# Householder tridiagonalisation on one core: the column in its unit's place, the norm out of the row product

**Profile.** How to read it: one execution, slowest core, us unless ns; L and a number is a source line. 1 busy time by engine, 2 the same in 40 slices (tenths; PEclk the granted TensorE clock), 3 DMA queues, 4 the chain that set the end, 5 groups by cost and what they waited for, 6 DMA issues and landing times.

```text
span 2111.5 us, 26747 instructions
## 1 busy us (share of the span) xinstructions
PE 1474.4 (70%) x5344; PEld 1086.6 (51%) x5344; DVE 1515.7 (72%) x9480; ACT 732.8 (35%) x2122; POOL 192.9 (9%) x855
## 2 busy tenths in 40 slices
PE   4777777777877777776722331157759999999994
PEld 4666666666666666666611320044554554645542
DVE  6887887887887888888889999996564353433435
ACT  2333333333333333333322332251125354354444
POOL 2111111111111111212120000000000000000000
PEclk7555555555555555555555555588879999999997
DMA  4000000000000000000000000000000000000002
GB/s 134 1 1 1 1 1 1 1 1 1 1 1 1 1 1 1 1 1 1 1 1 0 1 1 0 1 0 0 0 0 0 0 0 0 0 0 0 0 0 79
DMA packets 13209, 12.60 MB, mean 6 GB/s; under 512 B 624, under 2 KB 10000, under 8 KB 13072
## 3 DMA queue, kind: packets, MB, share of 16 engines
q1 hardware_dynamic: 13072, 11.23, 1.9%
HBM read 7.03 MB, written 4.19 MB: 5 GB/s over the span
## 4 chain that ended last, share of the span: by engine, by line
DVE 52%; PE 37%; issue 6%; ACT 3%; DVEq 1%; POOL 0%; ACTq 0%; POOLq 0%
PE bank L1042 17%; PE bank L836 8%; DVE rowD L1405 3%; DVE wk L1242 3%; PE bank L795 3%; PE bank L1051 3%; DVE AE L1271 2%; DVE sc L1261 2%; DVE q L1419 2%; DVE xst L1199 2%; DVE sc L1168 2%; DVE sc L1225 2%; PE bank L1025 2%; DVE sc L1288 2%; DVE sc L1256 2%
## 5 line engine op out<-in xcount | busy, mean ns | idle before, releaser
L1042 PE MATMUL bank<-G,WihT 128*128 128x256 f32 (+2 forms) x624 | 293.6, 626 | 16.2 <-DVE G L1829 16.2
L795 PE MATMUL bank<-ident,AE 128*128 128x128 f32 x383 | 148.4, 457 | 208.9 <-DVE AE L1271 200.0
L846 PE MATMUL bank<-AE,yc 128*128 128x2 f32 x764 | 203.7, 359 | 29.4 <-DVE yc L1199 13.3
L592 ACT ACTIVATE v_raw<-I_tile,AE,NB 128x1 f32<-128x1 f32 x382 | 133.7, 381 | 237.0 <-DVE NB L1175 237.0
L846 PEld LDWEIGHTS bank<-AE,yc 128*128 128x128 f32 x764 | 181.8, 318 | 64.0 <-DVE yc L1199 43.9
L836 PEld LDWEIGHTS bank<-AE 128*128 128x128 f32 x764 | 182.5, 319 | 58.9 <-DVE AE L1309 58.9
L1042 PEld LDWEIGHTS bank<-G,WihT 128*128 128x128 f32 x624 | 127.7, 207 | 159.2 <-issue 116.7
L836 PE MATMUL bank<-AE 128*128 128x2 f32 (+31 forms) x764 | 198.7, 382 | 8.6
L585 ACT ACTIVATE sc<-sc 128x1 f32<-128x1 f32 x254 | 51.5, 203 | 431.4 <-DVE sc L1225 431.4
L929 PE MATMUL bank<-dx,pair_bf 128*128 128x448 bf16 (+1 forms) x54 | 26.1, 484 | 219.8 <-DVE dx L1371 219.8
L795 PEld LDWEIGHTS bank<-ident,AE 128*128 128x128 f32 x383 | 60.2, 198 | 230.5 <-DVE AE L1271 221.5
(11 more groups left out here) (469 smaller groups left out, 3031.2 us busy)
## 6 DMA issues: line engine op xcount, KB each, us to landing
out_dram<-xs SPq DMA_DIRECT2D x16, 256.0 KB, 3.2
adj_sb<-in_adj_dram SPq DMA_DIRECT2D x1, 256.0 KB, 2.8
b_bc<-in_L_gnn_b_dram SPq DMA_DIRECT2D x2, 64.0 KB, 2.8
W1s<-in_L_gnn_W_dram SPq DMA_DIRECT2D x1, 64.0 KB, 2.5
W2s<-in_L_gnn_W_dram SPq DMA_DIRECT2D x1, 64.0 KB, 2.3
Wg0s<-in_L_gnn_Wg_dram SPq DMA_DIRECT2D x1, 64.0 KB, 2.2
Wg1s<-in_L_gnn_Wg_dram SPq DMA_DIRECT2D x1, 64.0 KB, 1.9
bg_bc<-in_L_gnn_bg_dram SPq DMA_DIRECT2D x1, 64.0 KB, 3.5
```

What stands on the lines that cost most here:

```text
L592: ins = nc.scalar.activation(v_raw[odd][:, t:t + 1], I_[:, t, lead:lead + 1], ACT.Identity, bias=AE[:, t, here_a(j):here_a(j) + 1], scale=nb)
L795: ins = nc.tensor.transpose(banks[j % 2][:, t * P:(t + 1) * P], AE[:, t, here_a(j):here_a(j) + 1].to_broadcast([P, P]), ident[:])
L846: ins = nc.tensor.matmul(banks[odd][:, N:N + 2], yc[odd][:, 0, t:t + 1].to_broadcast([P, P]), AE[:, t, place:place + 2], start=(t == t0), ...
L1042: ins = nc.tensor.matmul(shaped(banks[4 * s + g_][:, :], shape), WT[which][:, 4 * (wd - 1) + g_, :], rhs, start=start, stop=stop)
```

**Timings so far.**

| | before |
|---|---|
| median of 3 runs | 2115.23 us |
| profiled execution, its own time | 2113.25 us |
| its span | 2111.5 us |
| PE busy | 1474.4 us (70%) |
| DVE busy | 1515.7 us (72%) |
| ACT busy | 732.8 us (35%) |
| granted TensorE clock, 60 to 1000 us | 0.50 |

**Task.**

```python
deg = jnp.sum(A, axis=0) + jnp.sum(A, axis=1) - jnp.diagonal(A)
d_inv_sqrt = jnp.where(deg > 0, jax.lax.rsqrt(deg), 0.0)
L_norm = d_inv_sqrt[:, None] * (jnp.diag(deg) - A) * d_inv_sqrt[None, :]
_, U = jnp.linalg.eigh(L_norm)
agg = jnp.einsum('mn,bnd->bmd', U.T, features)
...
```

**Change tried.** The column no longer lies in `AE` but in `J`, a copy of the identity matrix, in the place of its own unit column (that of tile 1, for the first 128 columns, in an added column `N`). The row comes from a matmul of the column with `J` instead of a transpose, and the same product holds the sum of squares in the column's place. `floor`, `alpha` and the square root are taken from that product; `g` holds the pairs alone. VectorE's order is changed: floor, sign, root and the panel products stand ahead of the pair products. One multiplication (`gain`) is folded into `a_gain`. The next column stands ahead of the pair's scalars in both halves. `ay` goes to another bank.

```diff
+            return J[:, t, N:N + 1] if t == 1 and j < P else J[:, t, j:j + 1]       # a_of(j, t)
...
                 for t in range(t0, T):
-                    ins = nc.tensor.transpose(banks[j % 2][:, t * P:(t + 1) * P],
-                                              AE[:, t, here_a(j):here_a(j) + 1].to_broadcast([P, P]), ident[:])
+                    first, end = (j, P) if t == 0 else (P, N + 1) if t0 == 0 else (j, N)
+                    ins = nc.tensor.matmul(banks[j % 2][:, first:end], a_of(j, t).to_broadcast([P, P]),
+                                           J[:, t, first:end], start=True, stop=True)
                 ins.then_inc(arow_ready, 1)
...
-                    pairs_in = lambda t: swapped(t, i + 1)
-                    out_g = banks[4 + odd][:, 0:2 * (i + 1)]
...
+                        ins = nc.tensor.matmul(banks[4 + odd][:, 0:2 * i], a_of(j, t).to_broadcast([P, P]),
+                                               swapped(t, i), start=(t == t0), stop=(t == T - 1))
...
-                dve.wait_ge(g_ready, n)
-                sigma = banks[4 + odd][:, 2 * i + 1:2 * i + 2]
-                V.tensor_scalar(sc[odd][:, 1:2], sigma, 1e-36, None, ALU.max).then_inc(floor_ready, 1)
...
+                dve.wait_ge(arow_ready, n)
+                if t0 == 0:
+                    V.tensor_scalar(floor, banks[odd][:, j:j + 1], banks[odd][:, N:N + 1], 1e-36, ALU.add,
+                                    ALU.max).then_inc(floor_ready, 1)
+                else:
+                    V.tensor_scalar(floor, banks[odd][:, j:j + 1], 1e-36, None, ALU.max).then_inc(floor_ready, 1)
...
+                if i > 0 and t0 == 0:
+                    panel_product(j, 0)
+                    hh.post(V.tensor_scalar(sign, alpha, 0.0, -0.5, ALU.is_ge, ALU.add))
+                    at_sign = hh.n
+                    panel_product(j, 1)
+                    at_parts = hh.n
+                    hh.wait(at_sign)
+                    hh.post(V.tensor_tensor(half_abs, alpha, sign, ALU.mult))
+                    inverse_root()
+                    hh.wait(hh.n)
+                    both_roots()
+                    at_twice = hh.n
+                    dve.wait_ge(g_ready, j - k)
+                    hh.wait(at_parts)
+                    pairs_product(j, 0)
+                    pairs_product(j, 1)
+                    hh.wait(at_twice)
+                    norm_and_step()
+                    at_h = hh.n
+                    dve.wait_ge(erow_ready, j - k)
+                    lead_product(j, 0)
+                    inverses()
+                    at_inb = hh.n
+                    lead_product(j, 1)
+                elif i > 0:
+                    panel_product(j, 1)
+                    at_parts = hh.n
+                    hh.post(V.tensor_scalar(sign, alpha, 0.0, -0.5, ALU.is_ge, ALU.add))
+                    at_sign = hh.n
+                    inverse_root()
...
-                    hh.post(V.tensor_tensor(gain, rh, inb, ALU.mult))
...
+                hh.post(V.tensor_scalar(a_gain[:, ts], low_a, rh, inb, ALU.mult, ALU.mult))
+                dve.wait_ge(ay_ready, n)
+                hh.post(V.tensor_scalar(vy, y_lead, nb, ay, ALU.mult, ALU.add))
+                live = slice((j + 1) // P, T)
+                dve.wait_ge(v_ready, n)
+                hh.wait(hh.n)
+                V.scalar_tensor_tensor(out=a_cols(j + 1), in0=a_gain[:, live], scalar=vy, in1=z_low[:, live],
+                                       op0=ALU.mult, op1=ALU.subtract).then_inc(a_ready, 1)
+                dve.wait_ge(cl_ready, n)
+                hh(V.tensor_scalar(vc, c_lead, nb, y_lead, ALU.mult, ALU.add))
+                hh(V.tensor_scalar(vp, vc, nb, vy, ALU.mult, ALU.add))
```

More of the change, by code:

```diff
@@ L79, in spectral_lstm_kernel @@
         SPARE = N + 2 * PK
-        AE = sb("AE", [P, T, SPARE + 2])
+        AE = sb("AE", [P, T, SPARE])
         I_tile = sb("I_tile", [P, T, N])
@@ L225, in spectral_lstm_kernel @@
         seq_ = q
+        J = G[:].rearrange("p t n -> p (t n)")[:, 0:T * (N + 2)].rearrange("p (t n) -> p t n", t=T)
         spare = iter(G[:].rearrange("p t n -> p (t n)")[:, i * T * CW:(i + 1) * T * CW] for i in range(8))
@@ L320, in spectral_lstm_kernel @@
         (a_ready, arow_ready, g_ready, erow_ready, y_ready_, c_ready, root_ready, floor_ready, nb_ready, rh_ready, v_ready, vs_ready,
-         p_ready, low_a_ready, low_y_ready, vh_ready, ay_ready, cl_ready, w_ready, hh_link, spare_lead, leads_ready,
+         p_ready, low_a_ready, low_y_ready, vh_ready, ay_ready, cl_ready, w_ready, hh_link, nudge_ready, units_ready,
          ET_ready, ET_saved, update_ready, A_done, V_saved, Vall_zero, alpha_ready, S_ready_, S_saved, SM_ready,
@@ L325, in spectral_lstm_kernel @@
                              "rh_ready, v_ready, vs_ready, p_ready, low_a_ready, low_y_ready, vh_ready, ay_ready, "
-                             "cl_ready, w_ready, hh_link, spare_lead, leads_ready, ET_ready, ET_saved, update_ready, "
+                             "cl_ready, w_ready, hh_link, nudge_ready, units_ready, ET_ready, ET_saved, update_ready, "
                              "A_done, V_saved, Vall_zero, alpha_ready, S_ready_, S_saved, SM_ready, X0_ready, "
@@ L379, in steps_of, with a_of, a_cols @@
             return min(PK, STEPS - k * PK)
-        def here_a(j):
-            return SPARE if j % PK == 0 else N + 2 * (j % PK)
+        def a_of(j, t):
+            return J[:, t, N:N + 1] if t == 1 and j < P else J[:, t, j:j + 1]
+        def a_cols(j):
+            flat = J.rearrange("p t n -> p (t n)")
+            if j < P:
+                return flat[:, j:2 * N + 3:2 * N + 2 - j]
+            return J[:, 1, j:j + 1]
         def swapped(t, n):
@@ L512, in _ @@
             nc.gpsimd.tensor_copy(pair_bf[:], pair[:]).then_inc(consts, 1)
-            nc.gpsimd.tensor_scalar(nudge[:], I_, NUDGE, None, ALU.mult).then_inc(spare_lead, 1)
-            nc.gpsimd.tensor_copy(AE[:, :, SPARE + 1:SPARE + 2], I_[:, :, 1:2]).then_inc(spare_lead, 1)
-            nc.gpsimd.tensor_copy(AE[:, :, N + 3:N + 2 * PK:2], I_[:, :, 2:PK + 1]).then_inc(leads_ready, 1)
+            nc.gpsimd.tensor_scalar(nudge[:], I_, NUDGE, None, ALU.mult).then_inc(nudge_ready, 1)
+            nc.gpsimd.memset(J[:, :, N:N + 2], 0.0).then_inc(units_ready, 1)
+            nc.gpsimd.tensor_copy(J[:, :, 0:N], I_).then_inc(units_ready, 1)
             for j in range(STEPS):
@@ L519, in _ @@
                 pool.wait_ge(a_ready, n)
-                nc.gpsimd.tensor_tensor(a_low[odd][:, ts], AE[:, ts, here_a(j)], below[:, ts, lead],
+                nc.gpsimd.tensor_tensor(a_low[odd][:, ts], a_cols(j), below[:, ts, lead],
                                         ALU.mult).then_inc(low_a_ready, 1)
-                if i == 1 and k + 1 < PANELS:
-                    nc.gpsimd.tensor_copy(AE[:, :, SPARE + 1:SPARE + 2],
-                                          I_[:, :, c0 + PK + 1:c0 + PK + 2]).then_inc(spare_lead, 1)
+                if j == P - 1:
+                    pool.wait_ge(ay_ready, j)
+                    nc.gpsimd.tensor_copy(J[:, 1, N + 1:N + 2], I_[:, 1, P:P + 1]).then_inc(units_ready, 1)
                 pool.wait_ge(y_ready_, n)
@@ L536, in _ @@
                                           AE[:, ts, N:N + 2 * (i + 1):2]).then_inc(V_saved, 1)
[L537 to L541, removed]
             pool.wait_ge(rh_ready, STEPS)
@@ L592, in _ @@
                     ins = nc.scalar.activation(v_raw[odd][:, t:t + 1], I_[:, t, lead:lead + 1], ACT.Identity,
-                                               bias=AE[:, t, here_a(j):here_a(j) + 1], scale=nb)
+                                               bias=a_of(j, t), scale=nb)
                 ins.then_inc(v_ready, 1)
@@ L602, in _ @@
                 act.wait_ge(v_ready, n)
-                act.wait_ge(ay_ready, n)
-                act.wait_ge(low_a_ready, n)
                 if i == 0 and k > 0:
@@ L816, in panel_update @@
                 ins.then_inc(update_ready, 1)
-            pe.wait_ge(spare_lead, 2)
             for j in range(STEPS):
@@ L821, in _ @@
                 lead, t0, tl, n, odd = j + 1, c0 // P, (j + 1) // P, j + 1, j % 2
-                place = here_a(j)
                 column_as_row(j)
[L824 to L828, removed]
+                if i > 0:
                     pe.wait_ge(w_ready, j)
                     pe.wait_ge(vs_ready, j)
-                    if i == 1:
-                        pe.wait_ge(leads_ready, k + 1)
-                    pairs_in = lambda t: swapped(t, i + 1)
-                    out_g = banks[4 + odd][:, 0:2 * (i + 1)]
[L835 to L839, removed]
+                    for t in range(t0, T):
+                        ins = nc.tensor.matmul(banks[4 + odd][:, 0:2 * i], a_of(j, t).to_broadcast([P, P]),
+                                               swapped(t, i), start=(t == t0), stop=(t == T - 1))
+                    ins.then_inc(g_ready, 1)
```

(173 more changed lines are left out.)

**Effect.** Change in run time: +1.4%.

The changed kernel takes 2144.12 us (median of 4 runs, 2143.67 to 2145.10) against 2115.24 us, a ratio of 1.0136 (95% interval 1.0119 to 1.0154): 29 us slower. The forecast was 2073 us, in a range of 2038 to 2103 us.

What follows compares the result with a forecast made beforehand. The prediction took the tridiagonalisation, some 1,000 us of 254 steps in which VectorE hardly rests, as what the change acts on. Savings of 20 us in the first half and 22 us in the second took 2115 to 2073 us, range 2038 to 2103.

Steps and rivals of the forecast that it cites:

- The step that failed, second half: Second half: sending the column out first, with the pair's terms behind it, saves 0.18 us a step, 22 us.
- VectorE's rest of 0.44 us for the row: Second half: 0.77 us of work behind the column covers a row product of about 0.65 us, so this rest goes.
- 0.25 us for scalars in series: Second half, cost per step: the scalars now stand in series, some 0.25 us more.
- 0.12 us for the root: Second half, cost per step: the root from ScalarE may be waited for, some 0.12 us.
- The dearer row's term: First half: the four-pass row takes an estimated 1.17 us against 0.69 for a transpose pair, about 0.48 us more on the path.
- VectorE's rest was to stay at about 0.5 us: First half: VectorE still rests about 0.5 us per step, for the row instead of the pair product.
- The forecast's slower case: Wide row product takes about 1.7 us, weight loads unhidden: first half loses some 50 us, time near 2143; slower overall 0.11.

**Why the forecast was wrong.**

**Main cause.** The kernel became 29 us slower, 27 of it in the second half, where one tile is live. There the change writes the next column first and forms the scalars vc and vp and then w (the second of the pair) in series behind it, so that w starts 0.75 us after the column instead of 0.12; the pair product on TensorE (the column times the pairs) needs w, and the next step's y needs the pair product. That order alone, put into the old kernel with the column's factor formed as in the changed one, made the second half 76 us longer (428.7 to 505.0 us); one of the two scalars moved back ahead of the column took 17 us off the changed kernel's second half (455.3 to 438.4). The other parts of the change gained there, but less: in a step of the trace the way from the column to the end of the pair product grew from 1.02 to 1.64 us, and the way from there to the next column, where floor and root no longer stand, shrank from 2.27 to 1.83 us.

**Not the row, in the second half.** The row by a two-pass matmul is dearer than a transpose. But with transposes put back (and the norm left out) the second half of the changed kernel stayed at 454.8 us: the row ran under the scalars. Only with vc moved ahead as well did the transposes count, 438.4 to 417.0 us: the row, with the floor and the root behind it, lies next beneath the scalars, 0.13 us a step below them. It is why moving vc alone did not bring back the 428.7 us of before.

**The step that failed, second half.** The forecast said that VectorE's rest of 0.44 us for the row would be covered by the pair's scalars and so be saved, together with one multiplication, against 0.25 us for scalars in series and 0.12 us for the root: 0.18 us a step gained, 22 us. The rest was covered, and the time was not saved. For that the column had to come earlier once the scalars stood behind it. It did not: in the old kernel with the new order it started 0.97 us after the reciprocal of `nb`, as in the old order, so the scalars had cost next to nothing ahead of it. But w came later. VectorE's rest was counted as time to be won, while the step runs in a ring, pair product, y, scalars, w, pair product, and whatever fills the rest ahead of w lengthens the ring. In the old kernel with the new order the rest for the row vanished, and a rest of 0.55 us for the pair product appeared. The forecast's terms for the order, 0.44 us of rest saved against 0.25 us of series, are a gain of 0.19 us a step; the order cost 0.61 us a step there.

**The first half.** The forecast was 0.16 us a step gained, 20 us; 3 us were lost. The dearer row's term was right: 0.48 us estimated, 0.50 measured (600.3 to 536.9 us with transposes and the norm left out, 127 steps). For 0.16 us of gain all other parts of the change together had to win 0.64 us; they won 0.47 us (597.0 to 536.9). Why 0.17 us lack stays open. In the forecast's own terms VectorE's rest was to stay at about 0.5 us and came to 0.56, where it was 0.49. The trace points to two more places, neither tested alone. The chain of waits of the changed kernel over one step, 401 to 406 us, now holds a second product of TensorE:

```profile
401.23 1.24 PE bank L797 x4
...
404.08 1.03 PE bank L840 x4
...
405.13 0.29 DVE sc L1300
...
405.52 0.23 DVE G L1304
```

L840 forms from y the scalars that vy (L1300) needs. In the old step VectorE's own work lasted longer than that product, and vy started 0.14 us after the instruction before it (407.57 to 407.71). With part of this work moved ahead of the pair products VectorE is done first and waits: vy starts 0.37 us after it (404.76 to 405.13). And the column now starts 0.39 us after vy (405.13 to 405.52), against 0.31 us before (407.71 to 408.02).

**The way to the other side.** The forecast's slower case gave 2143 us, close to what came, by another way: a row of 1.7 us that costs the first half 50 us while the second keeps 22. The row took 1.23 us, and the loss lies in the other half: the first lost 3 us, the second 27. The number met by chance.

**What to carry to other kernels.**

In a loop whose steps depend on each other, a rest of an engine is a saving only if what fills it isn't on the ring that sets the step: draw the ring through every engine, and ask of each result that is moved back who needs it next. Here two scalars stood between VectorE instructions that depend on each other and cost next to nothing there; moving them away won nothing. Where the column and w each have a TensorE product waiting, both leads must be counted. A costlier product may be free in one stage and cost all that the change wins in another, so stages are judged one by one.

**What the runs showed of the hardware.**

An instruction of VectorE that needs the one before it starts later than one that does not. In the changed kernel's second half vc starts 0.13 us after the column, which it doesn't need and which takes 0.22 us; vp, which needs vc and waits for its semaphore, starts 0.32 us after it (903.51 to 903.83), when the 0.28 us of vc are over. The Trainium skill, page "VectorE: DVE Perf Modes", has both sides of it: its section "Two Vector instructions with no wait between them" lets an instruction that the page's rule doesn't hold back start before the earlier ones have finished, which the 0.13 us agrees with. Its section "The DRAIN you can't avoid" tells of eight copies that a semaphore after each cost nothing extra; these small instructions start 0.32 us apart with a semaphore's wait between them and 0.13 us apart without, and for them the measurement decides.

A float32 row by matmul took four passes and 1.23 us for two tiles where two transposes took 0.69 us, at a granted clock of 0.50, the lower level, in every stretch of these steps that was looked at. The four passes of the pair product took 1.06 us on their own (32 columns, old kernel) and 0.89 us right behind the row (26 columns, old kernel with the row by matmul).
